# Graph layer with random-feature attention: the output product turned, divided with tokens along the columns

### Which function is being tuned?

```python
xn = _layernorm(x, axis=-1)                       # 1250 x 1024
x = x + gnn(xn, edge_weight, W, b, src, dst) + mix(xn)
x = x + ffn(_layernorm(x, axis=-1))

def mix(x):                                       # 16 heads of 64, m = 256 features
    Q, K, V = heads(x @ wq.T), heads(x @ wk.T), heads(x @ wv.T)
    def phi(x):
        proj = x @ rf.T
        return concat([cos(proj), sin(proj)]) * exp(-sum(x * x) * 0.5) / sqrt(m)
    KV = einsum('bhnd,bhnv->bhdv', phi(K), V)
    QKV = einsum('bhnd,bhdv->bhnv', phi(Q), KV)
    Z = maximum(phi(Q) . sum_n phi(K), 1e-06)
    return (QKV / Z).reshape(B, T, D) @ wo.T
```

### What was edited?

Before, the query features were the stationary operand (125 tokens wide) and the sums the moving one (64 value columns and one for the denominator); a head's result had tokens on the partitions, was divided there by one number per token, and was transposed back. Now the sums are stationary (64 columns; a second block repeats the denominator's column 64 times) and the features move, up to 500 tokens at a time. Head 0 goes to the left 64 columns of the array and partitions 0 to 63 of the result, head 1 to the others; one bank holds the numerators, the other the denominators. The exponential factors of q come as a 128 x 1250 block from a product of the squares with a block matrix of ones. VectorE multiplies, bounds, inverts and scales whole chunks and writes the result where the transposes were copied to. The piece `("out", chunk, m)` now means half of the features of both heads, and the plans are reordered.

```diff
-        kv = sb("a_kv", [P, 2, NF, DV], F32)
+
+        kv = sb("a_kv", [P, 2, NF, 2 * DH], F32)
...
-        ob = sb("a_o", [TR, 4, P], F32)
         ot = sb("a_ot", [P, N], F32)
         es = sb("a_exp", [TR, 2, NT, 2], F32)
-        zt = sb("a_z", [TR, 4, 4], F32)
...
+        hones = sb("a_hones", [P, P], F32)
...
-        Q_PLAN = [[("p", 1, 0, 0, 12), ("n", 0)],
-                  [("p", 1, 0, 12, MM), ("p", 1, 1, 0, 12)],
-                  [("p", 1, 1, 12, 18), ("out", 0, 0), ("p", 1, 1, 18, MM), ("p", 1, 2, 0, 12), ("out", 0, 1),
-                   ("p", 1, 2, 12, MM)],
-                  [("n", 1), ("p", 2, 0, 0, MM), ("o", 0), ("w", 1)],
-                  [("p", 2, 1, 0, 8), ("out", 1, 0), ("p", 2, 1, 8, 16), ("out", 1, 1), ("p", 2, 1, 16, MM)],
-                  [("p", 2, 2, 0, 12), ("o", 1), ("w", 0)],
-                  [("v", 0), ("out", 2, 0), ("p", 2, 2, 12, MM), ("v", 1), ("out", 2, 1), ("k",), ("v", 2), ("o", 2),
-                   ("w", 2)]]
-
-        LAST_Q = [[("n", 0)],
-                  [("wo", 0)],
-                  [("out", 0, 0), ("wo", 1)],
-                  [("out", 0, 1), ("wo", 2)],
-                  [("o", 0), ("out", 1, 0), ("wo", 3)],
-                  [("out", 1, 1), ("wo", 4), ("wo", 5)],
-                  [("o", 1), ("out", 2, 0), ("out", 2, 1), ("wo", 6), ("wo", 7), ("o", 2)]]
+
+        T_COLS = [(0, 500), (500, 250), (750, 250), (1000, 250)]
+        T_DONE = (1, 3, 4)
+        T_ALL = [("t", n) for n in range(4)]
+        Q_PLAN = [T_ALL + [("p", 1, 0, 0, 12)],
+                  [("p", 1, 0, 12, MM), ("p", 1, 1, 0, 6), ("out", 0, 0), ("p", 1, 1, 6, 12)],
+                  [("p", 1, 1, 12, MM), ("out", 0, 1), ("p", 1, 2, 0, 12)],
+                  [("p", 1, 2, 12, MM), ("out", 1, 0), ("n", 1), ("p", 2, 0, 0, 12), ("w", 1)],
+                  [("p", 2, 0, 12, MM), ("p", 2, 1, 0, 8), ("out", 1, 1), ("p", 2, 1, 8, 16)],
+                  [("p", 2, 1, 16, MM), ("out", 2, 0), ("p", 2, 2, 0, 12), ("w", 0)],
+                  [("v", 0), ("p", 2, 2, 12, MM), ("out", 2, 1), ("v", 1), ("k",), ("v", 2), ("w", 2)]]
+
+        LAST_Q = [T_ALL,
+                  [("out", 0, 0), ("wo", 0)],
+                  [("out", 0, 1), ("wo", 1)],
+                  [("out", 1, 0), ("wo", 2)],
+                  [("out", 1, 1), ("wo", 3)],
+                  [("out", 2, 0), ("wo", 4), ("wo", 5)],
+                  [("out", 2, 1), ("wo", 6), ("wo", 7)]]
...
-                elif kind == "o":
-                    c = piece[1]
-                    o, size = chunk(c)
-                    if c == 0:
+                elif kind == "t":
+                    n = piece[1]
+                    o, size = T_COLS[n]
+                    if n == 0:
                         act.wait_ge(s_st, (j + 1) * 16)
-                    bank = filled(act, j, piece)
-                    nc.scalar.activation(ot[:, o:o + size], bank[:, 0:size], ACT.Copy).then_inc(s_ot, 1)
+                        act.wait_ge(s_fea, j * NE + FS + THR + 1)
+                        bank = fea[THR % 3]
+                    else:
+                        bank = filled(act, j, piece)
+                    nc.scalar.activation(ot[:, o:o + size], bank[:, 0:size], ACT.Exp, bias=c_ln[:, 0:1], scale=-0.5
+                                         ).then_inc(s_qsc, 1)
...
-                            act.wait_ge(s_out, j * 6 + 5 + k)
+                            act.wait_ge(s_out, j * 6 + 6)
...
-                        act.wait_ge(s_out, j * 6 + 6 + 2 * (c - 1) + h + 1)
+                        act.wait_ge(s_out, j * 6 + 6 + 2 * (c - 1) + m + 1)
                     sincos(NT + n, P, size, qf[:, h, 2 + m, 0:size], qf[:, h, m, 0:size])
...
-                def scaled(c, h):
-
-                    t0, nt = CH[c]
-                    prod = acc[h][0:TR, 0:nt * DV].rearrange("p (t v) -> p t v", v=DV)
-                    scale = es[:, 0, t0:t0 + nt, h]
-                    first = (2 * c + h) * 4
-                    dve.wait_ge(s_out, j * 6 + 6 + 2 * c + h + 1)
-                    nc.vector.tensor_tensor(zt[:, 0, 0:nt], prod[:, :, DH], scale, ALU.mult).then_inc(s_z, 1)
-                    dve.wait_ge(s_z, j * 24 + first + 1)
-                    nc.vector.tensor_scalar(zt[:, 1, 0:nt], zt[:, 0, 0:nt], Z_MIN, None, ALU.max).then_inc(s_z, 1)
-                    dve.wait_ge(s_z, j * 24 + first + 2)
-                    nc.vector.reciprocal(zt[:, 2, 0:nt], zt[:, 1, 0:nt]).then_inc(s_z, 1)
-                    dve.wait_ge(s_z, j * 24 + first + 3)
-                    nc.vector.tensor_tensor(zt[:, 3, 0:nt], zt[:, 2, 0:nt], scale, ALU.mult).then_inc(s_z, 1)
-                    dve.wait_ge(s_z, j * 24 + first + 4)
-                    nc.vector.tensor_tensor(ob[:, 0:nt, DH * h:DH * h + DH], prod[:, :, 0:DH],
-                                            zt[:, 3, 0:nt].unsqueeze(2).broadcast_to([TR, nt, DH]),
-                                            ALU.mult).then_inc(s_norm, 1)
+                def divided(c):
+
+                    o, size = chunk(c)
+                    num, den, scale = acc[0][:, 0:size], acc[1][:, 0:size], ot[:, o:o + size]
+                    done = j * 12 + 4 * c
+                    dve.wait_ge(s_out, j * 6 + 6 + 2 * c + 2)
+                    dve.wait_ge(s_qsc, j * 4 + 4 + T_DONE[c])
+                    nc.vector.tensor_tensor(den, den, scale, ALU.mult).then_inc(s_z, 1)
+                    dve.wait_ge(s_z, done + 1)
+                    nc.vector.tensor_scalar(den, den, Z_MIN, None, ALU.max).then_inc(s_z, 1)
+                    dve.wait_ge(s_z, done + 2)
+                    nc.vector.reciprocal(den, den).then_inc(s_z, 1)
+                    dve.wait_ge(s_z, done + 3)
+                    nc.vector.tensor_tensor(scale, den, scale, ALU.mult).then_inc(s_z, 1)
+                    dve.wait_ge(s_z, done + 4)
+                    nc.vector.tensor_tensor(scale, num, scale, ALU.mult).then_inc(s_ot, 1)
...
-                            ins = nc.vector.tensor_copy(kv[:, h, :, :].rearrange("p f v -> p (f v)"),
-                                                        acc[h][:, 0:NF * DV])
+                            sums = acc[h][:, 0:NF * DV].rearrange("p (f v) -> p f v", v=DV)
+                            nc.vector.tensor_copy(kv[:, h, :, 0:DH], sums[:, :, 0:DH])
+                            ins = nc.vector.tensor_copy(kv[:, h, :, DH:2 * DH],
+                                                        sums[:, :, DH:DV].broadcast_to([P, NF, DH]))
...
-                            scaled(*piece[1:])
-                        elif piece[0] != "k":
+                            if piece[2] == 1:
+                                divided(piece[1])
+                        elif piece[0] not in ("k", "t"):
...
+                if kind == "t":
+                    n = piece[1]
+                    o, size = T_COLS[n]
+                    if n == 0:
+                        free_fea(j, THR)
+                        bank = fea[THR % 3]
+                        pe.wait_ge(s_sq[0], j * 3 + 3)
+                    else:
+                        free(j, use(j, piece))
+                        bank = gen[use(j, piece) % 3]
+                    nc.tensor.matmul(bank[:, 0:size], hones[:, :], sq[:, o:o + size], start=True, stop=True
+                                     ).then_inc(s_fea if n == 0 else s_gen, 1)
...
-                else:
-                    c = piece[1]
-                    pe.wait_ge(s_norm, j * 6 + 6 + 2 * c + 2)
-                    for i in range(CH[c][1]):
-                        ins = nc.tensor.transpose(bank[:, i * TR:(i + 1) * TR], ob[:, i, :], ident[0:TR, 0:TR])
-                    ins.then_inc(s_gen, 1)
...
-                def output(c, h):
-                    nt = CH[c][1]
-                    if c == 0:
-                        pe.wait_ge(s_kve, j + 1)
-                    else:
-                        pe.wait_ge(s_norm, j * 6 + 6 + 2 * (c - 1) + h + 1)
-                    pe.wait_ge(s_sc, j * NU + NT + 4 * c + 6)
-                    for i in range(nt):
-                        for f in range(NF):
-                            ins = nc.tensor.matmul(acc[h][0:TR, i * DV:(i + 1) * DV], qf[:, h, f, i * TR:(i + 1) * TR],
-                                                   kv[:, h, f, :], start=(f == 0), stop=(f == NF - 1))
+                def output(c, m):
+
+                    size = chunk(c)[1]
+                    if m == 0:
+                        if c == 0:
+                            pe.wait_ge(s_kve, j + 1)
+                        else:
+                            pe.wait_ge(s_ot, j * 3 + 3 + c)
+                    pe.wait_ge(s_sc, j * NU + NT + 4 * c + 2 * m + 4)
+                    for f in (m, 2 + m):
+                        for part in range(2):
+                            for h in range(2):
+                                rows = slice(DH * h, DH * h + DH)
+                                ins = nc.tensor.matmul(acc[part][rows, 0:size], kv[:, h, f, DH * part:DH * part + DH],
```

(68 more changed lines are left out.)

### What did one profiled run look like?

One profiled execution on the slowest core, in us unless ns is written; L12 is line 12 of the kernel. 1 busy time (PEld: TensorE's weight loads), 2 busy tenths in 40 slices (PEclk: granted clock), 3 DMA queues, 4 the chain that ended last, 5 costly groups with the idle time before them and its releaser, 6 DMA issues. The chain is left out here.

```text
span 1609.5 us, 28907 instructions
## 1 busy us (share of the span) xinstructions
PE 1394.9 (87%) x9668; PEld 1110.7 (69%) x9669; DVE 985.0 (61%) x1946; ACT 719.6 (45%) x1112; POOL 146.8 (9%) x254
## 2 busy tenths in 40 slices
PE   1898988948999999999999999999859995799993
PEld 1676776736786877868778687786758874566662
DVE  6777767745638476483764837548456666655553
ACT  3333232344545655465554665556420006555453
POOL 4443443400000000000000000000010000000000
PEclk9999999978999999998999999999569997999997
DMA  4212122160001010000100001001134546222121
GB/s 139 86 65 100 61 87 74 61 225 27 1 21 35 0 55 0 26 29 0 55 0 26 29 13 42 0 26 69 53 113 158 161 161 239 77 84 78 60 71 51
DMA packets 50743, 106.88 MB, mean 66 GB/s; under 512 B 16562, under 2 KB 31154, under 8 KB 50324
## 3 DMA queue, kind: packets, MB, share of 16 engines
q1 hardware_dynamic: 50708, 106.43, 19.4%
HBM read 74.17 MB, written 32.25 MB: 66 GB/s over the span
## 5 line engine op out<-in xcount | busy, mean ns | idle before, releaser
L1127 PE MATMUL a_psg<-a_x,a_wt 128*128 128x500 f32 (+1 forms) x1728 | 389.7, 374 | 17.3 <-DVE a_x L981 12.0
L1127 PEld LDWEIGHTS a_psg<-a_x,a_wt 128*128 128x128 f32 x1728 | 300.6, 199 | 83.5 <-issue 27.3
L842 ACT ACTIVATE a_qf<-a_r 125x512 f32<-125x512 f32 (+2 forms) x176 | 102.9, 585 | 177.1 <-PE a_psa L1224 114.5
L1224 PEld LDWEIGHTS a_psa<-a_kv,a_qf 128*125 128x125 f32 x1280 | 161.2, 207 | 9.1 <-issue 7.4
L1224 PE MATMUL a_psa<-a_kv,a_qf 128*125 128x65 f32 x1280 | 162.0, 289 | 4.8 <-ACT a_qf L843 4.8
L379 DVE TENSOR_SCALAR n_ohs<-n_iotas,n_edget 125x1256 bf16<-125x1256 int16 x236 | 130.7, 554 | 46.0 <-issue 29.8
L993 DVE SCALAR_TENSOR_TENSOR a_r<-a_u,a_psf 125x512 f32<-125x512 f32 (+2 forms) x176 | 110.5, 628 | 50.7 <-ACT a_u L831 49.3
L831 ACT ACTIVATE a_u<-a_psf,a_cround 125x512 f32<-125x512 f32 (+2 forms) x176 | 107.5, 643 | 61.0 <-PE a_psf L1167 40.5
L466 PE MATMUL n_psa<-n_ohd,n_ohs 125*128 125x75 bf16 x2320 | 105.4, 204 | 24.9 <-DVE n_ohd L382 19.6
L1466 PE MATMUL o_pso<-a_x,o_oh 128*125 128x512 f32 x480 | 116.9, 403 | 7.0 <-DVE o_oh L1384 7.0
L843 ACT ACTIVATE a_qf<-a_u,a_cquarter 125x512 f32<-125x512 f32 (+2 forms) x176 | 117.1, 665 | 0.0
(11 more groups left out here) (262 smaller groups left out, 2098.8 us busy)
## 6 DMA issues: line engine op xcount, KB each, us to landing
a_x<-at_scr SPq DMA_DIRECT2D x12, 625.0 KB, 8.7
at_scr<-n_at SPq DMA_DIRECT2D x50, 125.0 KB, 1.9
n_xin<-in_x_dram SPq DMA_DIRECT2D x12, 512.0 KB, 4.2
o_x<-in_x_dram SPq DMA_DIRECT2D x12, 512.0 KB, 4.0
a_x<-x_scr SPq DMA_DIRECT2D x12, 512.0 KB, 4.2
o_of<-o_scr SPq DMA_DIRECT2D x12, 500.0 KB, 5.8
y_scr<-n_y SPq DMA_DIRECT2D x10, 512.0 KB, 2.7
a_wraw<-in_wk_dram SPq DMA_DIRECT2D x10, 512.0 KB, 3.2
```

The source lines that it names most:

```text
L842: nc.scalar.activation(sin_out, rb[n % 2][0:rows, 0:size], ACT.Sin, scale=-TWO_PI)
L1127: ins = nc.tensor.matmul(bank[:, 0:size], wt[:, m, pw, k, :], xa[:, px, k, o:o + size], start=(n == 0), stop=(n == MM - 1))
L1224: ins = nc.tensor.matmul(acc[h][0:TR, i * DV:(i + 1) * DV], qf[:, h, f, i * TR:(i + 1) * TR], kv[:, h, f, :], start=(f == 0), stop=(f == N ...
```

### How long did it take before?

| | |
|---|---|
| median of three runs | 1609.15 us (1609.03 to 1614.34) |
| the profiled execution | 1611.27 us, its span 1609.5 us |
| TensorE matmuls busy | 1394.9 us (87%) |
| TensorE weight loads busy | 1110.7 us (69%) |
| VectorE busy | 985.0 us (61%) |
| ScalarE busy | 719.6 us (45%) |
| output product (L1224), matmuls | 162.0 us busy, 1280 records |
| output product (L1224), weight loads | 161.2 us busy, 1280 records |

### What was predicted before the run?

TensorE was taken to set the pace: its work changes by -0.5 to +2 us a pass, a 1.6 us wait goes, 1 to 2 us return. Net about half a microsecond a pass gave 1613 us, range 1588 to 1660.

### What happened to the run time?

Run time went up by 5.0%.

The changed kernel takes 1690.53 us (median of 4 runs, 1688.94 to 1693.09) against 1610.61 us for the kernel before on the same chip: ratio 1.0499, 95% interval 1.0475 to 1.0522. The forecast was 1613 us, 1588 to 1660.

What follows compares the result with a forecast made beforehand.

Steps and rivals of the forecast that it cites:

- no clear change: Whole kernel: about half a microsecond net a pass, in seven passes and a last one; within 0.5% given 0.35.
- That the old product was bound by its weight loads, and that the turned one costs about the same: Output product on TensorE: set by weight loads, not its 65 columns, 17.1 us a pass; turned, 17.5 to 20 us.
- That the two column halves overlap: Turned output product: two heads in separate array halves overlap, giving 17.5 to 20 us a pass instead of serial 37.6.
- the 0.47 us estimated: TensorE, F32 record of 500 columns: estimated at twice the 0.235 us that FP32R takes.
- halves that do not overlap: Strongest other side, turned product: each pass gains some 17 us, kernel about 1740 us; slower by over 0.5% given 0.37.
- That the new sums of squares cost 2.3 us against 2.1: Squares of q on TensorE, each pass: the new sums cost about 2.3 us against 2.1.
- That a division takes nearly 6 us: VectorE's division: five operations of 128x500, 0.67 us each, but about 3 us for the reciprocal alone; nearly 6 us.
- That VectorE has room for it in the middle of the pass: VectorE in a looping pass: room for the longer division mid-pass, little at the end (9.28 of 10 us busy).
- That 1 to 2 us of wait come back at the end of the pass: End of a pass: VectorE has little room, so 1 to 2 us return after the 1.6 us transpose wait goes.
- That the last pass is about half a microsecond longer, like the others: Last pass of the attention stage: net change of about half a microsecond, as in each of the seven looping passes.

### Why was the prediction wrong?

The forecast was 1613 us, within 1588 to 1660, and no clear change; the kernel took 1690.5 us, 80 more than before. The main cause: TensorE's busy time stayed the same (1397.3 us, before 1394.9), but each looping pass got new waits. Two things make them. The division of whole chunks on VectorE costs 72.5 us: with all five of its operations cut to one column the kernel took 1618.0 us instead of 1690.5. The three sums of squares that occupy every general bank cost 47 us: with all four written over one another in one feature bank it took 1643.3 us. With both undone it took 1574.4 us, less than the 1608.5 us of the old kernel beside it. The waits are 13.4 us a pass, and half clock behind three of the four adds to that.

**That the old product was bound by its weight loads, and that the turned one costs about the same: right.** The forecast was 17.5 to 20 us a pass against 17.1. The pieces now take 3.51 us for 500 columns and 1.84 for 250, which is 4 x 3.51 + 2 x 1.84 = 17.7 us.

**That the two column halves overlap: right.** In them a record of 500 columns takes 3.51/16 = 0.22 us. The sum of squares, an F32 product over the full width, takes 0.46 us a record (two in 0.92 us), close to the 0.47 us estimated. The Trainium skill, page "TensorE: Matmul & The Clock Gate", section "Part 3: Packing small matmuls — row/col tiling", gives 2.38 times for three column tiles of 32 columns; here two of 64 give 0.46/0.22 = 2.1 times, so the trace agrees that column tiles run side by side. The one way to a slower kernel that was named with a time, halves that do not overlap, at 1740 us, is not what happened. The changed kernel is slower for reasons that were not named or were put too low.

**That the new sums of squares cost 2.3 us against 2.1: only their TensorE time was counted, and this is the first step that failed.** It is right as work (2.2 us). But where the old sums went into one feature bank, three of the four new ones go into the three general banks, ahead of a projection that needs one. ScalarE reaches them after 4 sine operations and a table load of 1.28 us. TensorE stood for 5.16 us and then did twelve products in 5.16 us instead of 2.9. The term was missing from the sum altogether; with the sums moved to the feature bank each of these passes was 6.4 us shorter.

**That a division takes nearly 6 us: right in size** (6.16 us; the reciprocal 3.29 us, forecast 3). **That VectorE has room for it in the middle of the pass: the second step that failed.** VectorE was busy only a third to a half of that time before, but a busy share says nothing of a chain with a deadline. The accumulator banks come free only at the division's end, and between two output products TensorE had only 4.2 us of other work in one place and 4.7 us in the other, less than the 6.16 us: it waited 2.35 and 1.77 us there.

**That 1 to 2 us of wait come back at the end of the pass: mis-sized.** It was 4.11 us. It falls one for one with the work of the last division: 4.1 us whole, 2.6 with the reciprocal on one column, 1.6 with all five operations on one column. The value tiles stand behind the division in VectorE's order, and TensorE needs their bank.

**The clock was left out.** After the longest wait TensorE's granted clock stood at 0.50 from 652.4 to 657.6 us, and 0.71 after the wait of 2.35 us; those two stretches cost 2.2 and 1.4 us against the same work at full clock. After the wait of 4.11 us it was 0.50 again, and 6.0 us of work there would take 3.4 at full clock, another 2.6. After the wait of 1.77 us it stayed at 1.00. The old pass had slow spells of its own: 1.5 us behind its second sum of squares, with TensorE busy all the time before, and 1.7 us behind its wait of 1.64 us. The Trainium skill, same page, section "Why this matters for your kernels", advises against idle gaps between bursts of matmuls because the engine falls back to half rate; the stretch after 652.4 us agrees.

**That the last pass is about half a microsecond longer, like the others: wrong in sign.** What follows the last key sums is 9.9 us shorter. The old last pass ran at a clock of 0.50 to 0.56 with 6.8 to 6.9 us for a piece of the output; in the changed one, the clock is 0.89 from 1195 to 1260 us, though it waits 5.39 and 5.72 us for divisions there. The faster end hides part of the loss.

The account of one looping pass with all four waits, from the transposes of one pass's key sums to those of the next: 112.2 us against 98.9 in a pass before, 13.4 more by the unrounded times. The waits are 14.0 us (the 13.4, and 0.6 for the low parts of the key features) against 3.6 (1.64, 0.42, 0.23 and some 1.3 for those low parts): +10.4. The slow clock costs 2.2, 1.4 and 2.6 us against 1.5 and 1.7: +3.0. TensorE's work is 0.6 us more for the product and 0.1 for the sums of squares, and 1.4 less for the transposes: -0.7. That is 12.7 us; the other 0.7 us are not accounted for.

### What carries over to other kernels?

When a product is turned, its consumers turn too: a division by one number per token became a division of whole 128-wide chunks, and the reciprocal on VectorE cost six times a multiplication per column here (6.25 against 1.04 ns). For each new piece in a fixed plan, ask which bank it holds, which engine empties it, and what that engine does first; a piece of 2 us of work held a bank for long enough to stop TensorE for 5. Compare the length of a chain with the other work that stands between its start and its deadline, and not with the idle share of its engine.

### What did the runs show of the hardware that was not expected?

- VectorE's reciprocal took 3291 ns for 500 columns and 1728 ns for 250, 6.25 ns a column; a multiplication beside it took 678 and 418 ns, 1.04 ns a column (both from the difference of the two lengths). The Trainium skill, page "VectorE: DVE Perf Modes", section "Walkthrough: the 8-slice pipeline in each mode", describes the reciprocal as an iterative divide with a repeat count of 8; the trace agrees that it costs a multiple of an ordinary operation; the ratio measured here is 6.
- An F32 product with 2 moving columns took 105 ns a record and one with 65 columns 107 ns, both with 125 stationary columns: up to 65 columns the moving side was free.
- Relief from waits need not return their clock. With the bank wait gone, in four of the seven looping passes the granted clock fell at another place, behind the second sum of squares, and 1.6 us of the 7.4 us gained there were lost again. Why it did so in some passes only, and why the old kernel's last pass stayed at 0.50 for 75 us (1122 to 1197 us) while the new one's did not, was not tried and stays open.
